# Embedding tower on one core: POOL's gathers in runs behind each chunk's last add

### What is the reference?

```python
def _L0_rec_ref(x0, k0, k1, k2):
    x = x0
    outputs = []
    for k in (k0, k1, k2):
        x = jnp.einsum('bhd,bmd,ohm->bod', x, x0, k)
        outputs.append(jnp.sum(x, axis=-1))
    return jnp.concatenate(outputs, axis=1)

e = jnp.stack([tbl_0[ids[:, 0]], ..., tbl_39[ids[:, 39]]], axis=1)   # (1024, 40, 16)
z = _L0_rec_ref(e, L0_rec_k0, L0_rec_k1, L0_rec_k2)                  # (1024, 384)
h = jnp.concatenate([z.reshape(z.shape[0], -1), dense_ctx], axis=1)
h = jnp.maximum(h @ W_top1 + b_top1, 0.0)
h = jnp.maximum(h @ W_top2 + b_top2, 0.0)
y = h @ W_top3
```

### Which lines change?

Both index copies and gathers were entries of one list, of which one or two entries came behind an add. Now the index copies come behind the first add of the group's first chunk, and the gathers behind the fourth add of each chunk: two or three in a run, five in the first group.

```diff
             def group(T, g, ahead):
-                work = []
-                for a in ahead:
-                    work.append(lambda a=a: indices(T, g + a))
-                    for q in range(FIELDS):
-                        work.append(lambda a=a, q=q: gather(
-                            idx[:, (g + a) % 2, q:q + 1], (g + a) % 2, q))
-                spread = np.linspace(0, len(work), CHUNKS * ADDS + 1).astype(int).tolist()
+
+                gathers = [(a, q) for a in ahead for q in range(FIELDS)]
+                spread = np.linspace(0, len(gathers), CHUNKS + 1).astype(int).tolist()
                 for c in range(CHUNKS):
...
                             pool.tensor_tensor(total, total, scaled[:, i, :],
                                                ALU.add).then_inc(add_done, 1)
-                        n = c * ADDS + i
-                        for what in work[spread[n - 1]:spread[n]]:
-                            what()
+                        if c == 0 and i == 1:
+                            for a in ahead:
+                                indices(T, g + a)
+                    for a, q in gathers[spread[c]:spread[c + 1]]:
+                        gather(idx[:, (g + a) % 2, q:q + 1], (g + a) % 2, q)
```

### What did one profiled run look like?

The page is one execution under the profiler, slowest core; times in us unless marked ns, Lnnn a source line. Parts: engine busy times, 40 slices in busy tenths (PEclk is TensorE's granted clock), DMA queues, the critical chain, the costliest instruction groups (busy, mean ns, idle before and its releaser), DMA issues.

```text
span 1374.7 us, 26056 instructions
## 1 busy us (share of the span) xinstructions
PE 1327.7 (97%) x5620; PEld 987.2 (72%) x5620; DVE 1106.5 (80%) x2978; ACT 810.9 (59%) x2805; POOL 1023.5 (74%) x870
## 2 busy tenths in 40 slices
PE   2699999999999999999999999999999999999998
PEld 1467777777777777777777777777777777777776
DVE  2369999888888888888888888888898887766563
ACT  1356666666666666666666666666666665555462
POOL 7598888878888778787887788878787876643341
PEclk9899999999999999999999999999999999999999
DMA  6532222222222222222122222221222222120000
GB/s 169 192 73 67 68 69 69 58 58 68 59 47 60 67 68 58 57 67 57 44 64 67 68 55 60 67 59 42 64 68 68 49 64 60 34 59 8 3 2 1
DMA packets 132158, 83.72 MB, mean 61 GB/s; under 512 B 93871, under 2 KB 99247, under 8 KB 131776
## 3 DMA queue, kind: packets, MB, share of 16 engines
q1 hardware_dynamic: 121792, 79.89, 20.9%
q0 software_dynamic: 10240, 2.64, 2.4%
HBM read 75.91 MB, written 3.94 MB: 58 GB/s over the span
## 4 chain that ended last, share of the span: by engine, by line
PE 90%; POOL 4%; issue 3%; DMA 1%; ACT 1%; DVE 1%; SPq 0%; DVEq 0%; ACTq 0%; POOLq 0%
PE Y L703 21%; PE Y L704 20%; PE Y L705 20%; PE pX L611 13%; PE pG L623 5%; PE pP L635 4%; POOL rows L314 2%; POOL acc L347 1%; PE pP L681 1%; PE pG L635 1%; PE pG L599 1%; PE pP L676 1%; PE pP L675 1%; DVE acc L429 1%; ACT scaled L545 1%
## 5 line engine op out<-in xcount | busy, mean ns | idle before, releaser
L545 ACT ACTIVATE scaled<-Y,eT 128x128 f32<-128x128 f32 x2560 | 729.3, 370 | 506.2 <-PE Y L705 499.2
L429 DVE SCALAR_TENSOR_TENSOR acc<-Y,eT,acc 128x128 f32<-128x128 f32 x2560 | 713.3, 342 | 193.6 <-PE Y L705 147.2
L703 PE MATMUL Y<-k1H,xH 128*128 128x512 f32 x1280 | 639.0, 499 | 7.9 <-DVE acc L429 5.9
L347 POOL TENSOR_TENSOR acc<-acc,scaled 128x512 f32<-128x512 f32 x384 | 505.4, 1316 | 77.3 <-ACT scaled L545 60.4
L705 PE MATMUL Y<-k1H,xL 128*128 128x512 f32 x1280 | 507.8, 397 | 0.0
L704 PE MATMUL Y<-k1L,xH 128*128 128x512 f32 x1280 | 507.7, 397 | 0.0
L314 POOL DMA_INDIRECT rows<-in_table,idx x300 | 300.4, 1001 | 48.9 <-issue 23.4
L703 PEld LDWEIGHTS Y<-k1H,xH 128*128 128x128 f32 x1280 | 242.8, 190 | 108.7 <-issue 47.7
L343 POOL TENSOR_TENSOR acc<-scaled 128x512 f32<-128x512 f32 x128 | 175.3, 1370 | 187.8 <-ACT scaled L545 185.8
L704 PEld LDWEIGHTS Y<-k1L,xH 128*128 128x128 f32 x1280 | 244.3, 191 | 87.2 <-issue 50.6
L705 PEld LDWEIGHTS Y<-k1H,xL 128*128 128x128 f32 x1280 | 241.7, 189 | 57.4
(11 more groups left out here) (69 smaller groups left out, 301.1 us busy)
## 6 DMA issues: line engine op xcount, KB each, us to landing
prod<-e SPq DMA_DIRECT2D x224, 240.0 KB
eRep<-e SPq DMA_DIRECT2D x32, 240.0 KB
rows<-in_table,idx POOLq DMA_INDIRECT x300
eBlk<-eT SPq DMA_DIRECT2D x256, 10.0 KB
e<-rows SPq DMA_DIRECT2D x192, 20.0 KB
G<-in_k SPq DMA_DIRECT2D x1, 2560.0 KB, 11.1
mixed<-e SPq DMA_DIRECT2D x32, 80.0 KB
k<-in_k SPq DMA_DIRECT2D x1, 2560.0 KB, 8.9
```

What stands on the lines that cost most here:

```text
L347: pool.tensor_tensor(total, total, scaled[:, i, :], ALU.add).then_inc(add_done, 1)
L429: dve.scalar_tensor_tensor(total, Y[s % RING][:, q * H:(q + 1) * H], eT[:, g % 2, c, m:m + 1], total, ALU.mult, ALU.add).then_inc(stt_done, 1)
L545: o = act.activation(scaled[:, a, q * H:(q + 1) * H], Y[s % RING][:, q * H:(q + 1) * H], ACT.Copy, scale=eT[:, g % 2, c, m:m + 1])
L703: pe.matmul(y_, xH[:, half, x], k1H[:, w], start=True, stop=False)
```

### What were the times without the change?

| | |
|---|---|
| time, median of 3 runs | 1378.51 us (1376.4 to 1378.84) |
| the profiled execution: time, span | 1376.55 us, 1374.7 us |
| PE busy | 1327.7 us, 97% of the span |
| DVE busy | 1106.5 us, 80% |
| POOL busy | 1023.5 us, 74% |
| ACT busy | 810.9 us, 59% |
| chain that ended last, by engine | PE 90%, POOL 4%, issue 3%, DMA, ACT and DVE 1% each |

### Faster or slower?

Run time stayed within half a per cent, up by 0.16%.

| | before | after |
|---|---|---|
| median of 22 runs each | 1377.10 us | 1379.15 us |
| lowest to highest | 1371.31 to 1380.01 us | 1376.64 to 1381.10 us |
| ratio, 95% interval | | 1.0016 (1.0009 to 1.0024) |
| span of the profiled execution | 1374.7 us | 1377.9 us |

The change costs 2 us, 0.16%.

A forecast was written before the change was run, and what follows sets the result against it. The prediction took TensorE to set the pace, busy 799.43 of 800 us from 200 to 1000 us. It summed 4 us saved on weight-load waits and 0 at the start: 1378.5 - 4 = 1374.5 us, range 1367 to 1379.5.

The forecast's parts named there:

- POOL's fourth add of a chunk moves ahead: In the loop's chunks, gathers moved behind the fourth add let it start about 2 us earlier, releasing VectorE's fold earlier.
- a sixth of the 23.6 us: TensorE's weight loads wait 20.8 us for VectorE's folds and 2.8 for ScalarE; a sixth, 4 us, was counted as removed.
- the start stays as it is: At the start, the third group's tenth gather still follows the eighth add, so loads come no sooner: 0 us.
- both gather gaps: On POOL, 0.16 us ahead of a gather between adds, 0.30 us in a run, so 1.25 us counted per gather.
- The collision that was named as the way to the other side: Gather runs collide with VectorE's two-operand work and stretch to 1.74 and 5.12 us; POOL falls behind: 1385 us; slower 0.13.

### Why was the prediction wrong?

The forecast was a gain of 4 us, and 2 us were lost (ratio 1.0016, 1.0009 to 1.0024). The main cause is POOL's load in the first group. That group has 16 adds and 20 gathers on POOL, and the change made this queue longer and not shorter: POOL took 45.9 us for it before and 48.3 us after (a wait of 1.5 us left out), and TensorE started the second group's banks 2.5 us later (at 99.44 us, not 96.95). How much that load holds up shows when it is taken away. With the ten gathers of the third group issued before it, in the 13.7 us in which POOL waited for ScalarE, the changed kernel took 1364.9 us, ratio 0.9908 to the kernel before (0.9891 to 0.9925).

**That POOL's fourth add of a chunk moves ahead and VectorE waits less for it: right.** Behind 125 us, past the first group, VectorE's waits for POOL's adds fell from 23.5 us to 0.3 us. Before, and then after:

```profile
DVE acc L429 <- POOL acc L347: 23.5, 33, 1.3
...
PEld Y L703 <- DVE acc L429: 12.5, 35, 0.7
```

```profile
PEld Y L701 <- DVE acc L427: 9.8, 29, 0.7
...
DVE acc L427 <- POOL acc L343: 0.3, 2, 0.2
```

**That a sixth of the 23.6 us in which TensorE's weight loads wait would go, 4 us: wrong.** In the loop nothing was gained. The weight loads waited 12.5 us for folds behind 125 us before and 9.8 us after, but the loop, counted by TensorE's matmuls, took 947.8 us before and 948.6 us after. Over all kernels it took 947.8 to 948.8 us with spread gathers (three traces) and 948.6 to 950.4 us with runs (five traces). So the 2.7 us that the weight loads waited less were no lost time of TensorE's matmuls. With the first group relieved, spread gathers took 1366.1 us and runs 1364.9 us, each 0.9908 of the runs of the kernel before beside them. VectorE's waits of 20.4 us with spread gathers were slack. So were the 39 us that VectorE's 224 products gave back (mean 1100 ns before, 925 ns after, as 97 of them and not 136 overlapped an add of POOL): they returned as waits of VectorE for TensorE, 147.2 us before and 206.8 us after.

**That the start stays as it is, because the tenth gather still follows the eighth add: wrong.** The order was read rightly, the time was not. From POOL's first add to the tenth gather's start it was 21.8 us before (52.30 to 74.10) and 23.5 us after (51.66 to 75.20), and from the first add to the first add of the next group 45.9 us before and 49.8 us after, 1.5 us of that a wait. Before, and then after:

```profile
52.30 1.27 POOL L343 TENSOR_TENSOR acc<-scaled 128x512 f32<-128x512 f32 x1 [14.48 <-ACT scaled L545]
...
74.10 1.15 POOL L314 DMA_INDIRECT rows<-in_table,idx  x1 [0.31 <-issue]
...
98.19 1.30 POOL L343 TENSOR_TENSOR acc<-scaled 128x512 f32<-128x512 f32 x1
```

```profile
51.66 1.27 POOL L339 TENSOR_TENSOR acc<-scaled 128x512 f32<-128x512 f32 x1 [13.65 <-ACT scaled L543]
...
75.20 0.94 POOL L314 DMA_INDIRECT rows<-in_table,idx  x1 [0.30 <-issue]
...
93.73 1.27 POOL L343 TENSOR_TENSOR acc<-acc,scaled 128x512 f32<-128x512 f32 x1 [1.51 <-ACT scaled L543]
...
101.42 1.29 POOL L339 TENSOR_TENSOR acc<-scaled 128x512 f32<-128x512 f32 x1
```

The reason stands in the gaps: POOL went from add to gather in 0.16 us and from gather to add in some 0.02 us, but from gather to gather in 0.30 us and from add to add in 0.14 us. A gather and an add that alternate cost 0.18 us of gaps, and in runs they cost 0.44 us. Over the first group the gaps add up to 4.4 us before and 7.1 us after, without the wait, while POOL's work between them took 41.5 and 41.2 us. The prediction had both gather gaps and priced them in the loop only, where POOL has time to spare; for the start it counted 0.

**What the early folds gained was given back.** TensorE was 12 matmuls ahead at 80 us and 10 behind at 100 us. VectorE came earlier to the third group's first product (the elementwise product that it forms ahead for that group's first layer), which needs rows that had still to be gathered, stored and loaded, and waited 4.87 us for it, not 1.54; the folds behind it in the queue waited too, and TensorE stood for 5.10 us. When that product was moved to the end of the group, the time was 1378.1 us, against 1378.9 us in the runs of the kernel before beside it (ratio 1.000, 0.999 to 1.0009), and other waits for POOL took most of the place. When all ten gathers were put behind the first chunk, the product waited for nothing, and the time was 1381.0 us: the folds of the next chunk waited instead.

**The clock moved and cost the same.** The mean granted clock from 80 to 100 us fell from 0.83 to 0.66 of full speed, but from 50 to 80 us it rose from 0.90 to 0.96. After TensorE's idle stretches of 2.56 and 5.10 us, its matmuls followed one another at 0.43 us, the 1.2 GHz level, up to 96 us; before, they did so from 86.5 to 93.2 us, and also from 62.7 to 66.1 us, behind an idle stretch of 2.65 us that the change removed. At 2.4 GHz they take 0.23 us. Past 60 us 14 matmuls were followed at 0.43 us in either kernel, so what the change added is idle time of TensorE: 9.1 us of waits for folds and not 5.9.

**The collision that was named as the way to the other side: a part of it is there, the size is not.** Gathers in runs did not stretch to 5 us: the 300 behind the first twenty took 0.98 us on average, 1.00 before, and none over 1.5 us. The early gather of 5.12 us ran beside a VectorE subtraction of 128x5120 elements that took 5.49 us (19.18 to 24.67 us), and no such instruction comes later. But the product that had taken 0.69 us beside a gather took 1.90 us beside an add of POOL, and the runs put POOL's adds of the next chunk right there. The Trainium skill, GPSIMD Engine Reference, section Specifications, says that GpSimd shares its SBUF interfaces with VectorE and contends with instructions that have two SBUF inputs. This product has two, and the trace agrees: 0.69 us against 1.90 us.

**What stays open.** With the first group put back to spread gathers and the runs kept in the loop, the time was 1378.2 us, ratio 1.0011 (0.9999 to 1.0022); with runs in the first group alone it was 1378.8 us, ratio 1.0012 (1.0002 to 1.0021). The second shows a loss in the first group. The first does not show that the loss is gone without it. In that execution the product met an add by chance and took 2.12 us in the old order too, and TensorE went on 38.9 us behind POOL's first add, against 36.8 in the profiled execution of before and 39.1 in the changed kernel. How the 2 us divide between the longer queue and such a collision is not settled. Nor is a loss in the loop excluded: the five kernels with runs there took 1.3 us longer for it on average, in one trace each. With the product moved to the end of the first group the longer queue cost nothing measurable, but the same move was not tried on the kernel before, so it does not show that the early product is the whole loss.

### What carries over to other kernels?

Price a reordering first in the stage where the engine that is reordered sets the pace, however short that stage is: here most of the loss arose in one group of 32, and in the loop POOL had slack. An engine that comes earlier to an in-order wait for data that comes no earlier gains nothing, so follow each unblocked engine to its next wait. Where a prologue leaves the loaded engine idle, moving work into that gap was worth 12 to 13 us; other orders of the gathers within the full stage cost 2 to 4 us.

### What did the runs show of the hardware?

- POOL's gaps depend on what follows what: 0.30 us from one gather to the next, 0.16 from an add to a gather, 0.14 from an add to an add, and about 0.02 from a gather to an add. On the page, the idle time of POOL ahead of the 300 gathers that is put down to issue went from 23.4 to 60.3 us.
- A product of VectorE with two inputs in SBUF (120x512 f32) takes 0.67 to 0.70 us when no add of POOL overlaps it, also beside a gather: 88 of the 224 before, 127 after. Where an add overlaps it, it took 0.67 to 2.38 us before (136 products, 94 of them over 1 us) and 0.68 to 1.93 us after (97, of which 70).
